# Five waits and the gram products change places in a four-sequence language-model tower

**Profiler page.** The page is one execution under the profiler, slowest core; times in us unless marked ns, Lnnn a source line. Parts: engine busy times, 40 slices in busy tenths (PEclk is TensorE's granted clock), DMA queues, the critical chain, the costliest instruction groups (busy, mean ns, idle before and its releaser), DMA issues. The chain is left out here.

```text
span 2646.8 us, 36918 instructions
## 1 busy us (share of the span) xinstructions
PE 2009.4 (76%) x13224; PEld 1498.2 (57%) x13224; DVE 1752.8 (66%) x5806; ACT 532.1 (20%) x947; POOL 400.1 (15%) x336
## 2 busy tenths in 40 slices
PE   5678682899695764997886828995959179869997
PEld 3676331767592333865853317675924067458886
DVE  2875679996484699984746899864848995322221
ACT  1222231022122220031222310321223001212221
POOL 2033000001340000001530000013300000134443
PEclk9588786897797885988887958977979679789998
DMA  7301011022000101040010110220001010068886
GB/s 183 62 1 20 8 44 38 32 65 56 10 9 11 28 28 65 2 96 33 2 19 12 44 64 2 64 56 9 1 8 48 8 65 33 22 148 214 215 216 157
DMA packets 158520, 145.44 MB, mean 55 GB/s; under 512 B 102238, under 2 KB 133698, under 8 KB 156242
## 3 DMA queue, kind: packets, MB, share of 16 engines
q1 hardware_dynamic: 114514, 74.24, 10.8%
q10 hardware_dynamic: 26752, 49.89, 6.2%
q0 software_dynamic: 17088, 19.10, 4.6%
HBM read 120.84 MB, written 24.46 MB: 55 GB/s over the span
## 5 line engine op out<-in xcount | busy, mean ns | idle before, releaser
L1898 POOL DMA_INDIRECT rows_d<-xn,slot_u x48 | 46.7, 973 | 1635.1 <-DVE slot_u L1868 1621.6
L1585 PE MATMUL bank<-arena 128*128 128x256 f32 x1024 | 249.7, 394 | 0.0
L1559 PE MATMUL bank<-xT,arena 128*128 128x512 f32 x512 | 232.5, 608 | 16.9 <-ACT arena L1519 16.9
L1600 PE MATMUL bank<-arena 128*128 128x32 f16 x4096 | 157.3, 192 | 68.4 <-DVE arena L1478 68.4
L1585 PEld LDWEIGHTS bank<-arena 128*128 128x128 f32 x1024 | 192.0, 195 | 23.1
L1600 PEld LDWEIGHTS bank<-arena 128*128 128x128 f16 x4096 | 152.8, 118 | 86.6 <-DVE arena L1478 62.5
L2053 DVE TENSOR_SCALAR arena<-bank,arena 128x256 f32<-128x256 f32 x76 | 37.8, 539 | 217.4 <-PE bank L1995 217.4
L1559 PEld LDWEIGHTS bank<-xT,arena 128*128 128x128 f32 x512 | 99.4, 195 | 142.6 <-issue 137.7
L829 DVE SCALAR_TENSOR_TENSOR arena<-arena,long_w 128x512 f32<-128x512 f32 x248 | 165.4, 744 | 0.1
L1306 POOL TENSOR_TENSOR arena<-arena,level_mask 128x512 f32<-128x512 f32 x96 | 126.6, 1332 | 242.6 <-ACT arena L1080 122.4
L1475 DVE TENSOR_TENSOR arena<-arena,iota_x 128x2048 f16<-128x2048 f16 x128 | 155.8, 1217 | 0.0
(11 more groups left out here) (359 smaller groups left out, 3900.9 us busy)
## 6 DMA issues: line engine op xcount, KB each, us to landing
arena<-in_W ACTq DMA_DIRECT2D x76, 512.0 KB, 4.3
arena<-in_fir_long SPq DMA_DIRECT2D x8, 2048.0 KB, 12.1
arena<-in_downT SPq DMA_DIRECT2D x64, 256.0 KB, 2.8
arena<-in_up SPq DMA_DIRECT2D x16, 1024.0 KB, 9.5
arena<-rows_d ACTq DMA_DIRECT2D x38, 256.0 KB, 3.7
arena<-in_W SPq DMA_DIRECT2D x8, 1024.0 KB, 7.8
rows_d<-arena SPq DMA_DIRECT2D x15, 256.0 KB, 3.9
arena<-in_wq SPq DMA_DIRECT2D x1, 2048.0 KB, 8.8
```

What stands on the lines that cost most here:

```text
L1559: last = nc.tensor.matmul(B[n % 2][:, :], tab_d[:, (n // 2) % 2, n % 2, k, :], xT[:, k, :], start=(k == 0), stop=(k == KD - 1))
L1585: last = nc.tensor.matmul(B[6 + t % 2][:, 0:D], grid[:, j, t * P:(t + 1) * P], tab_u[:, j, :], start=(j == 0), stop=(j == XC - 1))
L1600: last = nc.tensor.matmul(B[n % 4][:, t * YC:(t + 1) * YC], hx[:, t // SIDE, :, t % SIDE], hw[:, i, t // SIDE, :, t % SIDE], start=(i == 0 ...
```

**Old kernel.**

| | us |
|---|---|
| three runs: median (lowest to highest) | 2648.63 (2646.74 to 2654.69) |
| the profiled execution | 2648.92 |
| its span in the trace | 2646.8 |
| TensorE busy in it | 2009.4 (76%) |
| VectorE busy | 1752.8 (66%) |
| ScalarE busy | 532.1 (20%) |
| GpSimd busy | 400.1 (15%) |

**Computes.**

```python
h = tok(x)                                  # four embedding tables by id range, three projections; 4 x 512 tokens, 256 wide
h = h + attn(layernorm(h))                  # short convs, delta rule, two FIRs, gated mix, output product
h = h + peer(layernorm(h))                  # product keys: top 16 of 64 x 64, 16 experts a head, 8 heads
h = h + ssm(layernorm(h))                   # W_in, decay scan, gate, W_out
h = h + moe(layernorm(h))                   # 2 shared experts, 3 of 15 routed experts per token
# in attn, per head:
M = where(strict_lower, kb @ k.T, 0)        # kb = k * beta: the gram products of the keys
T = solve_triangular(eye + M, eye, lower=True, unit_diagonal=True)
```

**Change tried.**

- The gram products and their ScalarE copies leave the start of attention. They run in the sequence in front: at the end of the first head, and in the other rounds beside the shared experts, two ahead of the second layer of expert 0 and two ahead of that of expert 1. They use other banks (6 and 7), and their result `M_T` has another place in the arena.
- The marks are scattered right behind the rows, ahead of the barrier; GpSimd waits for both before it counts up `iter_done`.
- The barrier clears only `every_round` (11 names); the names of the head and of the end of a sequence are cleared by SyncE at the start of the next round.
- In the product keys, the norm of the next sequence is cut in two: VectorE gives the variance ahead of tile 1 of the top-k, and takes the root up again ahead of tile 2. ScalarE's root stays behind the twelfth `down`; the transposes of the normed rows come behind the eighteenth `down`, six `down` and two `sim` later.
- VectorE's last 18 long taps run ahead of the bias sum of the shared experts instead of behind it.
- The ids of the next sequence are worked on behind the first masks of attention instead of ahead of them.

```diff
+        head_names = names[names.index("toep_in0"):names.index("gram_ps")]
         attn_names = names[names.index("gram_ps"):names.index("sim_ps")]
         peer_names = [n for n in names[names.index("sim_ps"):names.index("xz_ps")] if n not in ("up_ps", "shared_in")]
+        end_names = names[names.index("xz_ps"):names.index("slot_ready")] + ["up_ps", "shared_in"]
+        every_round = names[:names.index("toep_in0")] + names[names.index("slot_ready"):]
+        assert sorted(head_names + attn_names + peer_names + end_names + every_round) == sorted(names)
...
+            norm_begin_vector(v)
+            norm_end_vector(dve, v, use, src, rms)
+
+        def norm_begin_vector(v):
             v.settle()
             for t in range(NT):
                 v.step(nc.vector.bn_aggr(ln_mv[:, t, :], ln_part[:, t, :]))
             v.settle()
             v.step(nc.vector.tensor_scalar(ln_ve[:, 1, :], ln_mv[:, :, 1], float(D), None, ALU.mult))
             nc.vector.tensor_scalar(ln_ve[:, 0, :], ln_mv[:, :, 1], 1e-5, None, ALU.add).then_inc(S["ln_var"], 1)
+
+        def norm_end_vector(dve, v, use, src, rms=False):
             dve.wait_ge(S["ln_std"], use + 1)
...
+        def gram_tensor(pe, n):
+
+            if n == 0:
+                pe.wait_ge(S["unitT_ready"], 6)
+            elif n == 1:
+                pe.wait_ge(S["fir_ready"], 4)
+            else:
+                pe.wait_ge(S["gram_ready"], n - 1)
+            odd = n % 2
+            r = slice(64 * odd, 64 * odd + 64)
+            for t in range(2 * (n // 2), 2 * (n // 2) + 2):
+                tt = slice(t * P, (t + 1) * P)
+                for c in range(KD):
+                    at = (KD * (t % 2) + c) * P
+                    last = nc.tensor.matmul(B[7 - odd][:, at:at + P], unitT[r, 1, c, tt], unitT[r, 2, c, tt],
+                                            start=True, stop=True)
+            last.then_inc(S["gram_ps"], 1)
+
+        def gram_scalar(act, n):
+            act.wait_ge(S["gram_ps"], n + 1)
+            t = 2 * (n // 2)
+            nc.scalar.copy(M_T[:, t:t + 2, n % 2:H:2],
+                           B[7 - n % 2][:, :].rearrange("p (t h c) -> p t h c", t=2, h=KD)).then_inc(S["gram_ready"], 1)
...
             long_fir(pe, 1)
+            for n in range(4):
+                gram_tensor(pe, n)
...
             fir_windows(act, 1)
+            for n in range(4):
+                gram_scalar(act, n)
...
-            for n in range(4):
-                odd = n % 2
-                r = slice(64 * odd, 64 * odd + 64)
-                for t in range(2 * (n // 2), 2 * (n // 2) + 2):
-                    tt = slice(t * P, (t + 1) * P)
-                    for c in range(KD):
-                        at = (KD * (t % 2) + c) * P
-                        last = nc.tensor.matmul(B[n][:, at:at + P], unitT[r, 1, c, tt], unitT[r, 2, c, tt],
-                                                start=True, stop=True)
-                last.then_inc(S["gram_ps"], 1)
...
-            for n in range(4):
-                act.wait_ge(S["gram_ps"], n + 1)
-                t = 2 * (n // 2)
-                nc.scalar.copy(M_T[:, t:t + 2, n % 2:H:2],
-                               B[n][:, :].rearrange("p (t h c) -> p t h c", t=2, h=KD)).then_inc(S["gram_ready"], 1)
...
-            if ahead:
-                ids_vector(dve, v, S["ids_in"], S["rows_ready"])
-
             for t in range(NT):
                 dve.wait_ge(S["gram_ready"], 2 * (t // 2) + 2)
                 v.link(V.tensor_tensor(U_m[:, t], M_T[:, t], spread(level_mask[:, 0, :], 1, H), ALU.mult))
                 V.tensor_tensor(U_m[:, t], spread(ident[:, :], 1, H), U_m[:, t], ALU.subtract).then_inc(S["u0_ready"], 1)
+            if ahead:
+                ids_vector(dve, v, S["ids_in"], S["rows_ready"])
...
             if ahead:
+                yield "norm", 0
+            yield from (("sim", n) for n in (6, 7))
+            yield from (("down", n) for n in range(12, 18))
+            if ahead:
                 yield "turn", 0
-            yield from (("sim", n) for n in (6, 7))
-            yield from (("down", n) for n in range(12, 16))
             for n in range(6):
-                yield from (("down", 16 + 2 * n + k) for k in range(2))
+                yield from (("down", 18 + 2 * n + k) for k in range(2))
                 if ahead:
                     yield "qkv", n
             if ahead:
                 yield "beta", 0
-            yield from (("down", n) for n in range(28, XC))
+            yield from (("down", n) for n in range(30, XC))
...
                     embed_vector(dve, v, S["embedded"], 0)
+                    norm_begin_vector(v)
+                if t == 2 and ahead:
                     dve.wait_ge(S["turn_ps"], 2 * KD)
-                    norm_vector(dve, v, 1, emb)
+                    norm_end_vector(dve, v, 1, emb)
...
+                elif kind == "norm":
+                    norm_scalar(act, 1)
                 elif kind == "turn":
-                    norm_scalar(act, 1)
                     turn_scalar(act, xT_next, 2, 4, 5)
...
                     last.then_inc(S["bias_ps"], 1)
+            if ahead:
+                for n in range(2):
+                    gram_tensor(pe, n)
             pe.wait_ge(S["hid_out"], 2)
             second(0)
+            if ahead:
+                for n in range(2, 4):
+                    gram_tensor(pe, n)
             second(1)
...
                         fir_windows(act, 1)
+                elif ahead:
+                    for n in range(4):
+                        gram_scalar(act, n)
...
+            if ahead:
+                long_taps(dve, v, TAP_CHUNKS[2], TAP_CHUNKS[3])
             for half in range(2):
                 dve.wait_ge(S["bias_ps"], half + 1)
                 t2 = slice(2 * half, 2 * half + 2)
                 V.tensor_tensor(hid[:, t2, :], hid[:, t2, :], B[4 + half][:, :].rearrange("p (t c) -> p t c", t=2),
                                 ALU.add).then_inc(S["hid_out"], 1)
             dve.wait_ge(S["hid_out"], 2)
-            if ahead:
-                long_taps(dve, v, TAP_CHUNKS[2], TAP_CHUNKS[3])
...
-            pool.wait_ge(scattered, (b + 1) * (16 * NT * TAKE))
             pool.wait_ge(S["marks_ready"], 2)
-
-        def scatter_marks(pool, b):
-
-            pool.sem_inc(marks_begun, 1)
             for t in range(NT):
                 for k in range(TAKE):
                     nc.gpsimd.indirect_dma_start(marks_d, bass.IndirectOffsetOnAxis(ap=slot_u[:, t, k:k + 1], axis=0),
                                                  marks[:, t, k], None).then_inc(marked, 16)
+            pool.wait_ge(scattered, (b + 1) * (16 * NT * TAKE))
             pool.wait_ge(marked, (b + 1) * (16 * NT * TAKE))
...
-        def clear_round(sp, cleared):
+        def clear_round(sp):
 
             sp.wait_ge(iter_done, 4)
-            for n in names:
-                if n not in cleared:
-                    sp.sem_clear(S[n])
+            for n in every_round:
+                sp.sem_clear(S[n])
             sp.sem_clear(iter_done)
             sp.sem_inc(go_on, 1)
 
         def sequence_sync(sp, b, ahead):
             if ahead:
                 attn_sync(sp, b)
+            for n in head_names + end_names:
+                sp.sem_clear(S[n])
...
-            clear_round(sp, attn_names + peer_names)
+            clear_round(sp)
...
             pool.wait_ge(iter_done, 1)
             finish_sequence(pool, b + 2)
-            scatter_marks(pool, b)
```

More of the change, by code:

```diff
@@ L219, in build @@
         scattered = sem("scattered")
-        marked, marks_begun = sem("marked"), sem("marks_begun")
+        marked = sem("marked")
         routed = sem("routed")
@@ L275, in build @@
         zeros = kb[:, 0:HALF]
-        a = Arena(arena_t, 17408, 19456)
+        M_T = Arena(arena_t, 17408, 19456).take(NT, H, P)
+        a = Arena(arena_t, 14608, 16384)
         u_adj = a.take(D)
@@ L294, in build @@
         neg_wT = a.take(NT, KD, P)
-        M_T = a.take(NT, H, P)
         L_T = a.take(NT, H, P)
-        a.at = 13152
+        a.at = 12400
         rows = a.take(NT, EMB_ALL)
@@ L302, in build @@
         lowT = a.take(T, parts=EMB_LOW)
+        assert a.at <= 14608
         P_m = win[:, :, :].rearrange("p w c -> p (w c)").rearrange("p (t h c) -> p t h c", t=NT, h=H)
@@ L2187, in _ @@
             sp.sem_inc(stored, 16)
-            clear_round(sp, [])
+            clear_round(sp)
             with sp.Fori(0, BATCH - 1) as b:
```

**Forecast.** No engine is full around the change, so waits that hand work between engines were counted: 45 + 6 + 15 + 42 − 8 = 100 us, about 95 kept for the clock, giving 2554 us, range 2536 to 2582.

**Effect.** The kernel now needs 4.2% less time.

The changed kernel took 2540.07 us (median; 2538.51 to 2544.68) against 2651.66 us of the kernel before in the same comparison: 0.9584 of it, 95% interval 0.9561 to 0.9606, or about 112 us less. 2554 us was forecast, with a range of 2536 to 2582.

A forecast was written before the change was run, and what follows sets the result against it.

The forecast's parts named there:

- Product keys: Product keys: VectorE's 14.7 us wait for ScalarE's root is filled with top-k; 14 in each of three rounds, 42 us.
- Shared experts: Shared experts: taps put ahead end TensorE's 9.4 us stall, grams give 5.1 back; 5 us net, three times, 15.
- Three loop boundaries: Round boundaries: grams and marks done earlier and fewer semaphores cleared save about 15 us at each of three, 45 in all.
- First boundary: The first head's boundary, which has no marks: about 6 us saved.
- Last round: End of last round: some 21 us of marks and landing end about 8 us behind the old barrier; plus 8 us.
- Clock: TensorE: denser work may lower its granted clock (0.829 in the mean), so about 95 us is kept of 100.
- The forecast of the slower side: Marks inside the round hold all four barriers by 8 us or more, VectorE's wait only moves: about 2665 us; slower 0.02.

**Why the prediction was right.**

**The main cause.** The change took away waits of engines for each other, and two of VectorE's places in the order are worth most of it. With only the cut norm put together again, so that VectorE waits 14.7 us for ScalarE's root in each of three rounds, the stage from the product keys to the experts was 13 us longer in each: 39 us. With only the last 18 filter taps put back behind the bias sum, where they held up TensorE, it was 11 us longer in each: 33 us. The marks are worth 16 us net and the move of the gram products 8 us, by the same kind of run. The shorter clearing of semaphores was not taken out alone, but the traces show it at all five barriers. At the first it went from 6.8 to 1.2 us behind VectorE's last operation, 5.6 us less. In the loop, 4.5 and 4.1 us from the last store to the opening became 1.8 and 1.7, 2.7 and 2.5 less. At the third boundary VectorE's last sum and the first row behind the opening lay 4.1 us apart and now 1.6, 2.5 less. Behind the last round VectorE waited 3.9 us before, and 1.2 in the changed kernel with the marks put back behind the barrier, 2.7 less. That is 16 us, and in none of the four kernels with another part undone did the barriers in the loop grow again (1.8 and 1.7 us in each). Together it makes 112 us, against the 104 us by which the profiled spans differ. So the parts nearly add up, to within what the two ways of reading a part differ by; some 8 us may be counted in two of them. The new place of the ids behind the first masks was not undone alone.

**Product keys: 42 us forecast, 39 measured.** The step was that VectorE's chain feeds the lookups that end the stage, and that a tile of top-k fills the wait. Both held: the wait of 14.74 us fell to 0.94 in the same round, and with the norm put together again it was 14.74 once more and cost 13 us a round.

**Shared experts: 15 us forecast, about 23 measured.** The forecast took off TensorE's wait for the taps, 9.4 us, and put on the time of the grams, 5.1; that leaves 4.3 a round, or 13 in all, which it rounded up to 15. The mechanism was right, two terms were mis-sized. The taps were counted with TensorE's wait alone; undoing their move costs 11.0, because TensorE's granted clock falls in that wait and the products behind it run slow (with the taps put back, 16 of them took 6.77 us at a granted clock of 0.54, against 3.72 at 1.00 ahead of the wait). And the grams were counted with their time at the boundary, 5.13 us for 32 products at a granted clock of 0.50; between the experts TensorE is already at full clock (1.00) and they take 2 x 1.71 = 3.4 us. With the grams put back at the start of attention the experts got only 3.0 to 3.7 us back in a round. A duration read behind a wait was here that of a slow clock, and did not carry to another place.

**Three loop boundaries: 45 us forecast, 33 measured.** This is the step that was most wrong in size (10.0 and 9.5 us at the two boundaries where the loop jumps back, 13.7 at the third). The forecast let the gram products, TensorE's wait for GpSimd and 2 us of clearing go whole, and gave nothing for what would come in their place. But with grams and marks out of the way, VectorE's and GpSimd's masks now start together and hold each other up: at the third boundary four of VectorE's 128x512 operations took 1.63 to 1.75 us instead of 0.69, and four of GpSimd's took 6.80 us, 1.70 each, against 1.27 alone. One added wait, which lets GpSimd begin behind VectorE, brought the kernel from 2540.2 to 2529.5 us; attention became 5.3, 3.1, 3.1 and 3.7 us shorter. The last three make some 10 of the 12 us that the boundaries fell short, though at the two with the jump 1.7 us of each are a higher granted clock of TensorE (16 products in 2.02 us instead of 3.75). The Trainium skill's page "SBUF — State Buffer", section "Who interferes with whom", says: "A DVE instruction with two SBUF inputs contends with a GpSimd instruction that reads SBUF" (DVE is VectorE); the trace agrees, with both engines' operations drawn out, 1.63 to 1.75 us and 1.70 us. The price could have been read before: at the first boundary, the only one without marks, the old kernel's GpSimd masks already ran beside VectorE's, and there VectorE's took 1.79 and 1.63 us. Its rows, timeline of before:

```profile
146.54 6.27 POOL L1306 TENSOR_TENSOR arena<-arena,level_mask 128x512 f32<-128x512 f32 x4 [122.37 <-ACT arena L1080]
146.56 1.79 DVE L1148 TENSOR_TENSOR arena<-arena,level_mask 128x512 f32<-128x512 f32 x1
...
148.39 1.63 DVE L1149 TENSOR_TENSOR arena<-ident,arena 128x512 f32<-128x512 f32 x1
```

A second term, not forecast either, goes with the loop's jump back: behind the two barriers with a jump VectorE's first mask comes 3.3 and 2.7 us behind GpSimd's (669.94 against 666.68 us, 1198.36 against 1195.70) and at the third boundary, without a jump, at the same time (1724.43 against 1724.46). That the jump itself is the cause no run shows.

**First boundary: 6 us forecast, 7.7 read** (5.2 up to it and 2.5 in the attention behind it). The forecast gave no terms for it, only that no marks stand there. Most of it was the clearing: the barrier opens 5.6 us sooner behind VectorE's last operation, as 103 fewer semaphores are cleared there; the forecast reckoned with some 44 fewer in a barrier, worth 2 us. With the gram products put back the attention behind it was only 2.7 us longer.

**Last round: 8 us loss forecast; right in kind.** With no head of a next sequence in it, the last round ends sooner than the marks (the first mark starts 6.9 us behind the start of the experts' second layer on TensorE, at the third boundary 5.6 us ahead of it), and VectorE waits 11.4 us at its end instead of 3.9. Against marks behind that barrier the loss is 8.4 us; against the kernel before, whose barrier was also longer, it is 4.5.

**Clock: 5 us kept back for nothing.** Denser work did not lower TensorE's mean granted clock: 0.829 before, 0.841 and 0.838 after. The wait for the taps cost clock rather than sparing it.

**The forecast of the slower side** was that marks inside the round would hold all four barriers. They hold only the last. In the rounds with a next sequence they are issued by 1715.9 us at the third boundary, 6.5 us ahead of the experts' end, and the barrier opens 1.6 us behind VectorE's last sum.

So the mechanisms held, and that the total came so near is in part luck, as misses of both signs made up for each other: the boundaries gave 12 us less than counted and the product keys 3 less; the experts gave 8 more and the first boundary 2 more, the last round lost 3.5 less, and the clock cost none of the 5 us kept back.

**What to carry to other kernels.**

Where no engine is full, list the waits stage by stage and ask for each what the engine could do in its place: work that another queue does not yet need belongs into the wait, not behind it. When a wait goes, look for what now starts at the same moment: here two engines' elementwise operations met and lost 10.7 us again, which one more semaphore wait gave back. And take an operation's duration at the granted clock of the place where it will run.

**What the runs showed of the hardware.**

- VectorE and GpSimd, each with 128x512 f32 elementwise operations out of SBUF, at the same time: 1.63 to 1.75 us and 1.70 us an operation, against 0.69 and 1.27 alone.
- A wait of TensorE cost more than its length: behind 8.6 us without a matmul the granted clock was 0.54 (about the lower level, 1.2 of 2.4 GHz), and 16 products took 3.05 us longer than the same 16 ahead of the wait.
- 42 semaphore clears fewer in SyncE's queue went with barriers shorter by 2.5 to 2.7 us, 103 fewer with one shorter by 5.6 us: about 55 to 65 ns each, an estimate from these differences.
- Behind a barrier at which the loop jumps back, VectorE began 3.3 and 2.7 us later than GpSimd, and before the change TensorE 3.2 and 3.3 us later than GpSimd (700.59 against 697.39 us, 1260.18 against 1256.90); at the third boundary, without a jump, VectorE and GpSimd began within 0.1 us. No run shows that the jump is the cause.
